# Two attentions in one kernel: another way to divide by the softmax sums, f32r masks and a remade start

**Profiler page.** One profiled execution on the slowest core, in us unless ns is written; L12 is line 12 of the kernel. 1 busy time (PEld: TensorE's weight loads), 2 busy tenths in 40 slices (PEclk: granted clock), 3 DMA queues, 4 the chain that ended last, 5 costly groups with the idle time before them and its releaser, 6 DMA issues.

```text
span 378.6 us, 7096 instructions; the slowest of 8 cores (373.0 to 378.6 us)
## 1 busy us (share of the span) xinstructions
PE 333.3 (88%) x1824; PEld 212.7 (56%) x1824; DVE 236.3 (62%) x488; ACT 150.9 (40%) x296; POOL 134.3 (35%) x143
## 2 busy tenths in 40 slices
PE   0287897999989999879999999989999999999951
PEld 0186776857647667544746576745644554554521
DVE  7785947303769134893670480279899778997454
ACT  2234134012323441333234511164355767767840
POOL 7243288101725494689168794020000000000101
PEclk9999899555999999898699995699699999999995
DMA  6919595500330016007210002010322000000000
GB/s 134 268 29 223 116 220 123 125 6 2 84 85 2 3 27 141 0 3 166 69 45 1 3 7 52 21 35 15 94 65 56 3 2 3 1 3 2 3 28 28
DMA packets 15237, 21.69 MB, mean 57 GB/s; under 512 B 3232, under 2 KB 6752, under 8 KB 15200
## 3 DMA queue, kind: packets, MB, share of 16 engines
q1 hardware_dynamic: 15200, 21.25, 23.7%
HBM read 3.81 MB, written 0.52 MB: 11 GB/s over the span
## 4 chain that ended last, share of the span: by engine, by line
PE 75%; DVE 9%; issue 4%; DMA 4%; ACT 3%; SPq 3%; POOL 1%; DVEq 0%; POOLq 0%; ACTq 0%
PE attn L871 10%; PE ring L881 9%; PE ring L996 9%; PE attn L897 8%; PE ring L853 5%; PE ring L934 5%; PE ring L948 4%; PE ring L960 4%; DMA steps<-hilo 4%; PE ring L854 4%; PE ring L922 3%; PE ring L978 3%; PE ring L968 2%; PE ring L825 2%; SPq L764 2%
## 5 line engine op out<-in xcount | busy, mean ns | idle before, releaser
L1053 ACT ACTIVATE probs<-ring 128x512 f32<-128x512 f32 (+1 forms) x208 | 109.2, 588 | 84.0 <-PE ring L856 28.4
L1390 DVE TENSOR_REDUCE mx<-ring 128x1 fp32r<-128x512 f32 x128 | 79.1, 682 | 14.2 <-PE ring L996 14.0
L1175 POOL TENSOR_TENSOR probs<-probs 128x256 f32<-128x256 f32 (+2 forms) x64 | 57.4, 916 | 14.6 <-ACT probs L1053 11.4
L1206 POOL TENSOR_TENSOR rstd<-var,neghalf 128x4 f32<-128x4 f32 (+1 forms) x8 | 9.3, 1169 | 149.9 <-DVE var L1275 149.9
L1188 POOL TENSOR_TENSOR rqk<-rtmp 128x256 f32<-128x256 f32 x32 | 24.5, 774 | 48.8 <-DVE rtmp L1317 44.2
L871 PE MATMUL attn<-probs,v 128*64 128x512 f32 (+3 forms) x192 | 41.4, 564 | 0.0
L1339 DVE TENSOR_REDUCE mx<-ring 128x1 f32<-128x512 f32 x64 | 33.3, 581 | 8.6 <-PE ring L937 6.4
L897 PE MATMUL attn<-probs,v 128*32 128x512 f32 x256 | 34.2, 604 | 2.4 <-ACT probs L1053 1.9
L934 PE MATMUL ring<-k,steps 128*128 128x512 f32 (+2 forms) x64 | 28.5, 487 | 5.6 <-DMA steps<-hilo 5.2
L1317 DVE TENSOR_TENSOR rtmp<-ring,rope 128x512 f32<-128x512 f32 x32 | 21.5, 685 | 14.1 <-PE ring L922 10.0
L853 PE MATMUL ring<-steps,k 128*128 128x512 f32 (+2 forms) x64 | 28.1, 439 | 2.4 <-DVE mx L1339 1.8
(11 more groups left out here) (131 smaller groups left out, 594.7 us busy)
## 6 DMA issues: line engine op xcount, KB each, us to landing
steps<-hilo SPq DMA_DIRECT2D x24, 256.0 KB, 3.9
steps<-hilo SPq DMA_DIRECT2D x24, 128.0 KB, 3.5
k<-hilo SPq DMA_DIRECT2D x8, 256.0 KB, 3.3
steps<-hilo SPq DMA_DIRECT2D x32, 64.0 KB, 2.0
rope<-rope_in_dram SPq DMA_DIRECT2D x2, 512.0 KB, 8.8
k<-hilo SPq DMA_DIRECT2D x8, 128.0 KB, 3.3
k<-hilo SPq DMA_DIRECT2D x16, 64.0 KB, 2.0
qs<-hilo SPq DMA_DIRECT2D x16, 64.0 KB, 2.0
```

The source lines that it names most:

```text
L1053: nc.scalar.activation(probs[:, SLOT_OF[u], c0:c1], bank_of(item)[:, c0:c1], ACT.Exp, scale=SCALE1 if item[0] == "unit1" else SCALE2).then ...
L1175: add(a[:, q0:], a[:, q0:], probs[:, SLOT_OF[u], c0:c0 + HALF - q0], ALU.add).then_inc(sum_done, 1)
L1390: last = V.tensor_reduce(mx2[:, a, b, HT * h + qb:HT * h + qb + 1], m[:, :], AX_X, ALU.max)
```

**Starting point.**

| | us |
|---|---|
| median of 3 runs | 379.99 (377.16 to 380.42) |
| profiled execution, its own time | 380.2 |
| its span, slowest core | 378.6 |
| TensorE (PE) busy | 333.3 (88%) |
| VectorE (DVE) busy | 236.3 (62%) |
| ScalarE (ACT) busy | 150.9 (40%) |
| GpSimd (POOL) busy | 134.3 (35%) |
| mean granted TensorE clock, by core | 0.898 to 0.910 |

**Computes.**

```python
y = layernorm(x)                                  # x: (8, 1024, 128), one batch entry per core
q, k, v = heads of y @ Wq.T, y @ Wk.T, y @ Wv.T    # 8 heads of 64
q, k = rope(q), rope(k)
probs = softmax(causal(q k^T / 8))                 # 1024 x 1024 in each head
x = x + layernorm((probs v) @ Wo.T)
# second block: layernorm, projections by expert (256 tokens each, 128, 64, 32, 16 inputs),
# 8 heads of 16, no mask, softmax over all 1024 keys, output projection by expert, residual
x = x + layernorm(ffn(layernorm(x)))
```

**Patch.** The division of the first attention is done in another way. Before, 8 one-column matmuls gave the sums as 128 x 8, VectorE inverted these, a matmul turned them, ScalarE copied the row, 8 matmuls repeated it over 64 rows each, and ScalarE copied that to SBUF. Now two matmuls with a 128 x 64 block of ones give the sums already repeated (128 x 512), and VectorE inverts them straight into `ot` in two halves of 256 columns. The causal masks are added by an f32r matmul of 256 columns instead of a bf16 one of 128. ScalarE normalises (`norm`) in place of VectorE, with a shift that GpSimd multiplies out, except before `resid`. At the start VectorE's memsets of `k1` and `qq` go to GpSimd, rows of ones come by DMA (`mark1`), and TensorE runs 14 matmuls whose result is not used. `joined` moves into `rope`. The table of durations, the priorities and the scheduler's constants are new, and so the order on each engine.

```diff
-    return [("sum1", n), ("turn1", n), ("repeat", n), ("scale", n)]
+    return [("sum1", n), ("recip", n, 0), ("recip", n, 1), ("scale", n)]
...
+BLANKS = [("blank",), ("mark1", 0), ("mark1", 1)]
...
+    if item == ("norm", "xn", 0):
+        out["A"].append((("mark1", 1), "S"))
...
+    if k == "blank":
+        out["G"].append((("stats", "x", 1), "G"))
+    if k == "mark1" and item[1]:
+        out["S"].append((("blank",), "G"))
+    if item == ("rot", 0, "k", 0):
+        out["G"].append((("blank",), "G"))
+    if k == "top1":
+        out["S"].append((("blank",), "G"))
+    if k == "unit1" and item[1] in (0, PAIRS) and item[2:] == (0, 0):
+        out["P"].append((("mark1", half_of(item[1])), "S"))
...
-    if k in ("sum1", "turn1", "repeat", "scale"):
+    if k == "sum1":
+        out["P"] += [(UNITS[first_unit(item[1] + 1) - i], "G") for i in (1, 2)]
+    if k == "recip":
         n = item[1]
-        if k == "sum1":
-            out["P"] += [(UNITS[first_unit(n + 1) - i], "G") for i in (1, 2)]
-            if n >= 2:
-                out["V"].append((("turn1", n - 2), "P"))
-        else:
-            out[first] += [last(i) for i in {"turn1": [("sum1", n)], "repeat": [("turn1", n)],
-                                             "scale": [("repeat", n)]}[k]]
-        if k == "turn1" and n >= 2:
-            out["A"].append((("repeat", n - 2), "P"))
-        if k == "repeat":
-            out["A"].append((("oproj", 0), "P") if half_of(n) else (WSPLITS[PAIRS - 1], "V"))
-        if k == "scale":
-            out["V"].append((("pv1", n, len(GROUPS1[half_of(n)]) - 1), "P"))
+        out["V"] += [(("sum1", n), "P"), (("oproj", 0), "P") if half_of(n) else (WSPLITS[PAIRS - 1], "V")]
+    if k == "scale":
+        n = item[1]
+        out["V"] += [(i, "V") for i in RECIPS[n]] + [(("pv1", n, len(GROUPS1[half_of(n)]) - 1), "P")]
...
-        identb = sb("identb", [P, P], BF16)
         mask32 = sb("mask32", [P, P])
-        maskt = sb("maskt", [P, P], BF16)
+        kmask = sb("kmask", [P, 3 * P], F32R)
+        qmask = sb("qmask", [P, 3 * P], F32R)
+        identr = sb("identr", [P, P], F32R)
         parts = sb("parts", [P, 2])
-        ones = sb("ones", [P, 32])
+        ones = sb("ones", [P, D1])
         zero = sb("zero", [P, 1])
         neghalf = sb("neghalf", [P, 2, NT])
 
...
+        onesrow = xn[0:H1].rearrange("p t e -> p (t e)")[:, 0:HALF]
...
-        joined = sb("joined", [P, 2, HT, 4, D2 + 1])
+        joined = rope[:, 1, 0:2 * HT * 4 * (D2 + 1)].rearrange("p (b t h d) -> p b t h d", b=2, t=HT, h=4)
...
+                if k == "mark1":
+
+                    b = item[1]
+                    if b:
+                        sp.wait_ge(blanked, 2)
+                        dst = k1[D1:D1 + 1, :, :, 1, :].rearrange("p s h t -> p (s h) t")
+                    else:
+                        sp.wait_ge(const_done, CONSTS)
+                        dst = k0[D1:D1 + 1, :, 1, :]
+                    sp.dma_start(dst.bitcast(F32), onesrow[0:dst.shape[1], :]).then_inc(ones1_placed[b], 16)
...
                     if diagonal:
-                        last = mm(s[:, c0:c0 + P], identb[:], maskt[:], start=False, stop=True, skip_group_check=True)
+                        at = c0 - (q0 - m0)
+                        last = mm(s[:, at:at + 2 * P], identr[:], kmask[:, P - (q0 - m0):3 * P - (q0 - m0)],
+                                  start=False, stop=True, skip_group_check=True)
...
-                        last = mm(m[:, w - P:w], maskt[:], identb[:], start=False, stop=True, skip_group_check=True)
+                        at = multiplied - w
+                        last = mm(m[:, multiplied - 2 * P:multiplied], identr[:], qmask[:, at:at + 2 * P],
+                                  start=False, stop=True, skip_group_check=True)
...
                 if k == "sum1":
                     n = item[1]
-                    pe.wait_ge(sum_done, max(after("sum_done", UNITS1[first_unit(n + 1) - i]) for i in (1, 2)))
+                    pe.wait_ge(sum_done, after_all("sum_done", [UNITS1[first_unit(n + 1) - i] for i in (1, 2)]))
 
                     for h in range(2):
-                        for t in range(HT):
-                            last = mm(m[:, HT * h + t:HT * h + t + 1], acc[:, n % 2, h, t * P:(t + 1) * P], ones[:, 0:1],
-                                      start=True, stop=True)
-                if k == "turn1":
-                    n = item[1]
-                    pe.wait_ge(vec_done, after("vec_done", ("sum1", n)))
-                    last = mm(m[0:2 * HT, 0:P], rsum[:, n % 2, :], ident[:], start=True, stop=True)
-                if k == "repeat":
-                    n = item[1]
-                    pe.wait_ge(evac_done, after("evac_done", ("turn1", n)))
-                    for h in range(2):
-                        for t in range(HT):
-                            row = HT * h + t
-                            last = mm(m[D1 * h:D1 * h + D1, t * P:(t + 1) * P],
-                                      ident[0:2 * HT, row:row + 1].to_broadcast([2 * HT, D1]), rrow[:, n % 2, :],
-                                      start=True, stop=True, skip_group_check=True)
+                        last = mm(m[D1 * h:D1 * h + D1, :], ones[:], acc[:, n % 2, h, :], start=True, stop=True,
+                                  skip_group_check=True)
...
+            for n in range(WARM):
+                mm(O[n % 2][:, 0:P], ident[:], ident[:], start=True, stop=True)
...
+                if k == "norm":
+                    _, n, c = item
+                    src, dst = tiles_of(n)
+                    which = int(n != "y")
+                    act.wait_ge(pow_done, after("pow_done", ("stats", stats_for(n), c)))
+                    if (n, c) == ("xn", 0):
+
+                        act.wait_ge(ones1_placed[1], 16)
+                    for t in range(HT * c, HT * c + HT):
+                        last = nc.scalar.activation(dst(t), src(t), ACT.Identity, scale=rstd[:, which, t:t + 1],
+                                                    bias=shift[:, which, t:t + 1])
+                    last.then_inc(evac_done, 1)
...
+                pool.wait_ge(pow_done, after("pow_done", item) - 1)
+                m = mean[:, int(n != "y"):int(n != "y") + 1, tiles(c)]
+                add(shift[:, which, tiles(c)], rstd[:, which, tiles(c)],
+                    m if n != "y" else m.to_broadcast([P, 2, HT]), ALU.mult).then_inc(pow_done, 1)
+
+            def blank():
+                pool.wait_ge(pow_done, after("pow_done", ("stats", "x", 1)))
+                nc.gpsimd.memset(qq[D1:P, :, :, 1, :].bitcast(F32), 0.0).then_inc(blanked, 1)
+                pool.wait_ge(blanked, 1)
+                nc.gpsimd.memset(k1[D1:P, :, :, 1, :].bitcast(F32), 0.0).then_inc(blanked, 1)
+                pool.wait_ge(blanked, 2)
...
+            ms(onesrow, 1.0).then_inc(const_done, 1)
             ms(k0[D1:P, :, 1, :].bitcast(F32), 0.0).then_inc(const_done, 1)
-            pool.wait_ge(const_done, CONSTS - 1)
-            ms(k0[D1:D1 + 1, :, 1, :].bitcast(F32), 1.0).then_inc(const_done, 1)
...
-                if k == "sum1":
-                    n = item[1]
-                    if n >= 2:
-                        dve.wait_ge(m_ready, after("m_ready", ("turn1", n - 2)))
-                    last = V.reciprocal(rsum[:, n % 2, :], m[:, 0:2 * HT])
+                if k == "recip":
+                    _, n, x = item
+                    cols = slice(HALF // 2 * x, HALF // 2 * (x + 1))
+                    dve.wait_ge(m_ready, after("m_ready", ("sum1", n)))
+                    if half_of(n):
+
+                        dve.wait_ge(m_ready, after("m_ready", ("oproj", 0)))
+                    else:
+                        dve.wait_ge(vec_done, after("vec_done", WSPLITS[PAIRS - 1]))
+                    last = V.reciprocal(ot[:, pair_of(n), cols], bank_of(("sum1", n))[:, cols])
                 if k == "scale":
                     n = item[1]
-                    dve.wait_ge(evac_done, after("evac_done", ("repeat", n)))
                     dve.wait_ge(pv_done, after("pv_done", ("pv1", n, len(GROUPS1[half_of(n)]) - 1)))
                     o = ot[:, pair_of(n), :]
                     last = V.tensor_tensor(o, O[n % 2][:, :], o, ALU.mult)
...
-                    V.tensor_copy(maskt[:], mask32[:])
-                    last = V.tensor_copy(identb[:], ident[:])
+                    V.memset(kmask[:].bitcast(F32), 0.0).then_inc(link, 1)
+                    V.memset(qmask[:].bitcast(F32), 0.0)
+                    V.tensor_copy(identr[:], ident[:])
+                    ch.wait()
+                    V.tensor_copy(kmask[:, P:2 * P], mask32[:]).then_inc(link, 1)
+                    ch.wait()
+                    V.tensor_scalar(mask32[:], mask32[:], -1.0, MASKED, ALU.mult, ALU.add).then_inc(link, 1)
+                    ch.wait()
+                    last = V.scalar_tensor_tensor(out=qmask[:, P:2 * P], in0=ident[:], scalar=-MASKED, in1=mask32[:],
```

(82 more changed lines are left out.)

62 lines of the change are left out of this document (32 added, 30 removed), and 57 rows, old and new, of tables (PATH, PULL).

**Forecast.** The prediction took TensorE to bound the kernel where the change acts. It summed 380 - 31 (division) - 1 (start) = 348, plus 4 for VectorE blocks and a sinking clock: 352 us, range 342 to 364.

**Outcome.** Change in run time: -9.6%.

| | before | after |
|---|---|---|
| median, us | 379.25 (377.16 to 380.42) | 342.97 (342.19 to 343.04) |
| ratio of after to before | | 0.904 (95%: 0.899 to 0.910) |
| span of the slowest core, us | 378.6 | 339.4 |
| mean granted TensorE clock, median of each die | 0.901, 0.906 | 0.953, 0.955 |
| time at half clock in a core, us | 72 | 31 |

The kernel became 36 us faster. One further execution of it took 372.45 us, with the clock at 0.79 to 0.80 on the four cores of one die; such executions are left out of all ranges and comparisons here. The last line of the table is worked out: the clock has two levels, 1.2 and 2.4 GHz, so a mean of 0.954 over 338 us is 2 x 0.046 x 338 = 31 us at the lower one.

The account below looks back on a forecast made before the run.

Parts of the forecast that it names:

- TensorE bounds, and its work comes off the end: First attention's division: TensorE is busy 333 us of 379 us, so most of what it loses there should shorten the kernel.
- 40.0 us of small products removed, 8.8 us of products with a block of ones added, 31 gained: TensorE, first attention's division: sums, transposes and repeats go, 16 products of 64 x 512 come; it loses some 31 us.
- A clock that sinks under denser work: TensorE's clock: expected to fall as work gets denser; shares an added 4 us with blocks on VectorE.
- waits on VectorE: VectorE: reciprocal blocks of 3.4 us hold back maxima and rotations; shares an added 4 us with the sinking clock.
- VectorE's 27 us of reciprocals hidden: VectorE, first attention's division: 16 reciprocals of 256 columns, 1.6 to 1.7 us each, all 27 us, mostly before its tight stretch.
- VectorE's total stays well below TensorE's: Whole kernel: VectorE's busy total of 236 us rises to 263 at most, against TensorE's 333 us.
- The strongest way to slower: VectorE: reciprocals hold ring banks and delay rotations and maxima, outweighing TensorE's saving; ends at about 386 us; slower 0.04.
- a term that the prediction had named and priced at nothing: VectorE gives up most normalisations to ScalarE; named in its total, with no time of its own in the sum.
- the 4 us on top: Added to the sum of 348 us for VectorE blocks holding back maxima and rotations, and for a sinking clock.
- Masks at 0: TensorE's causal masks: still 128 products, now 256 columns in f32r without the change of type; 0, perhaps a few us gained.
- start at 1 us: Kernel start: without VectorE's memsets the first normalisation comes 2 to 3 us earlier, of which about 1 is left.

**Why the prediction was right, and which of its steps were not.**

**The main cause of the measured 36 us.** The division of the first attention no longer sends small products through TensorE, and so it costs neither their time nor the clock that they bring down. TensorE's busy time accounts for 37.7 of the 39.5 us by which the span became shorter; its idle time stayed near 44 us. Two runs of the kernel after show this. With the old one-column sums and 8-row repeats put back into TensorE's stream, and nothing else changed, it took 395.0 us instead of 343.0. With full products of the same length at full clock it took 370.6 us. Of the 52 us, 27.6 are thus TensorE's time and 24.5 the clock: the small products raised the time at half clock from 32 to 83 us a core, and half of those 51 us is 26. From before to after, the time at half clock fell from 72 to 31 us, worth about 20 us of the 36; in the traces, all of it is in stretches that began while TensorE was busy without a gap in the old small products (42 us a core before, none after). To keep this gain TensorE must also not wait more than before, and for that the other parts of the change are needed: the sizes overlap with what those bring and cannot be added to them.

**How the gain is shared.** The new division alone, in the kernel before with its old priorities, took 365.6 us, 14 us less than before: TensorE was busy 24 us less and idle 9 us more. With the new priorities too, and some waits that cover less than they should, it took 358.0. With the normalisations put back on VectorE and the order made again, the kernel after took 353.4 us, 10.4 us more, of which 5 are lost before the first score product. With the bf16 masks put back it took 341.8, the same. What the start brings was not tried; the first score product comes at 46.4 us after and 46.7 before, by the median core, so it is little by then.

**TensorE bounds, and its work comes off the end: half right.** In the kernel after 29.5 us of added full products cost 27.6 us. In the kernel before, with its order kept, 20 us less of small products brought only 5 us, because TensorE was then idle 58 us instead of 45: it waited for the sums and for their inverses. Its clock now fell behind such waits, so that the time at half clock hardly changed, 66 us instead of 72. TensorE's work is worth what the order lets it be worth.

**40.0 us of small products removed, 8.8 us of products with a block of ones added, 31 gained: near the right size, for a partly wrong reason.** The added products took 8.2 us. The removed 40.0 us were read from busy times in which a good part was at half clock: on one core two steps' sums took 7.0 us behind each other at half clock, and one step's sums, repeats and transpose take 1.95, 1.57 and about 0.3 us at full. At full clock the removed work is about 8 x (1.95 + 1.57 + 0.3) = 31 us, and the net saving 22 us. The rest of the forecast 31 was the clock's, counted without being noticed, and only for the removed rows: the half clock also lengthened the products behind them.

**A clock that sinks under denser work: wrong, with the wrong sign.** The prediction added 4 us for this and for waits on VectorE. The mean clock rose from 0.90 to 0.95. The trace of before has the reason: on core 0 the clock goes to half at 176.6 us while TensorE is busy without a gap, 3.5 us of small products behind it. With these put back into the kernel after, it goes in their middle, between 106 and 108 us of core 4, out of value products at full clock and without a gap. The Trainium skill, on the page "TensorE: Matmul & The Clock Gate" in the section "Part 1: The HAM clock gate", says that a gate lets the array run at 1.2 or at 2.4 GHz by how busy it has been. The two levels agree with the traces here: the granted clock of a stretch is 1.00, 0.50 or a mix. Idle time brings it down here too, as at all 3.1 falls a core in the kernel after; but in the kernel before 4.0 of 6.5 falls a core came while TensorE had no idle time at all and its products were small.

**VectorE's 27 us of reciprocals hidden: nearly so, but not for the reason given.** Their size was right (1.73 us each, 27.3 in all, against 1.6 to 1.7 forecast). In the kernel after they make up 2% of the chain that ended last, some 7 us, and TensorE is idle no longer than before. But the reason given, that VectorE's total stays well below TensorE's, does not carry. With each reciprocal made twice the kernel took 375.5 us, and VectorE's share of busy time stayed at 72%: 28.1 us more of its time cost 32.5, half in waits (TensorE's idle time rose from 43.5 to 59.6 us) and half in the clock that fell behind them. There is thus no room for more. The strongest way to slower in the prediction, reciprocals that keep VectorE from its other work, is a real mechanism. Why it did not decide is shown in part: the same change takes the normalisations off VectorE, a term that the prediction had named and priced at nothing, and putting them back cost 10.4 us, about half of it at the start. That the order was made with the reciprocals in it is likely to be the rest, and was not tested.

**Why 343 and not 352.** The forecast let TensorE lose 31 us and added 4 us for waits and a lower clock. TensorE's busy time fell by 37.7 us and its idle time by 1.8. The terms that were mis-sized are thus the clock that comes back, and the 4 us on top, which had the wrong sign. That 352 lay as near as it did owes something to luck: the removed work was overstated by 9 us, as rows at half clock were taken for work, and the 20 us of the clock were left out.

**Masks at 0 and start at 1 us.** The masks hold: with the old ones put back the kernel took 341.8 us against 343.0. The start was not tested apart. The first transposes come 4 us earlier (10.9 us against 15.2 by the median core), but the first score product only 0.3 us earlier, so that the forecast of 1 us is near.

**What to carry to other kernels.**

Read the granted clock beside the busy time of the rows you mean to remove: a row at half clock takes nearly twice its time at full clock (3.5 us against 1.95 for a step's sums), and small products (one column, eight rows) can be what brought the clock down, so that full products of the same length are much cheaper. The price of an added microsecond on another engine is not in its share of busy time; double the suspected work, and the time tells. Work taken out of an order that is kept may bring little: 20 us less of small products brought 5. With the order made again the new division brought 14 us, and with the priorities of the kernel after too it brought 22, in a kernel whose results are wrong.

**What the runs showed of the hardware.**

The clock can fall while TensorE has no idle time, if its products are small: on core 0 of the kernel before it fell at 176.6 us, behind 3.5 us of one-column and 8-row products; on core 4 of the kernel after with them put back, value products ran from 101.56 us, small ones from 103.87, and the clock is at 0.61 in the stretch from 106 to 108. Full products of about the same length (64 of 128 x 512, 29.5 us in all) left the time at half clock at 32 us. Sixteen records of one-column sums took 1.95 us at full clock and up to 3.5 at half. A VectorE reciprocal of 128 x 256 from PSUM took 1.73 us, 2.5 times VectorE's multiplication of 128 x 512 (`scale`) at 0.69 us, for half the columns.
